# Node values of a two-layer graph kernel: one stacked product turned back by four small ones, and an earlier low part

### What does this kernel compute?

```python
h = jnp.maximum(_layernorm(x, axis=-1), 0.0)
# second layer; K = 16 node values, W1: 128 x 16, W2: 16 x 128 x 128, b: 16 x 128
node = h @ W1
hw = jnp.einsum('nc,kcf->nkf', h, W2)
x = jnp.einsum('nk,nkf->nf', node, hw)
x = adj @ x
x = x + node @ b
x_out = x_before + relu(x)
```

### What does the change do?

The node values are made once, stacked: at rows 0, 32 and 64 of `ps_node_t` stands the same sum. ScalarE copies the three into `node_three` (rounded to fp32r), and VectorE replaces the second by the low part. Four products then turn the stack back: a tile of `node_three` (96 rows) as weights against `back_sum` (96 x 16, identities at rows 0 and 32 and zeros elsewhere), which gives the node-major sum of high and low part. ScalarE copies it to `node`; VectorE's `tensor_reduce` goes. `node_low` moves ahead of `prep_ln` and the last combine of the group. `variance` has 5 instructions in place of 6, and `ln_scales` loses a copy.

```diff
@@ -142,7 +142,8 @@
         ln2 = sb("ln2", [P, G, 2])
         w1_hi = sb("w1_hi", [P, P], F32R)
         w1_lo = sb("w1_lo", [P, P], F32R)
-        w1_both = sb("w1_both", [P, 2 * K], F32R)
+
+        back_sum = sb("back_sum", [3 * ROOM, K], F32R)
 
 
         with ExitStack() as early:
@@ -285,6 +286,7 @@
         s_node = sem("node_copied")
         s_node_t = sem("node_t_copied")
         s_node_lo = sem("node_t_low_ready")
+        s_node_back = sem("node_turned_back_in_psum")
         s_b = sem("bias_high_ready")
         s_b_lo = sem("bias_low_ready")
         s_prod = sem("mix_products_ready")
@@ -699,8 +701,12 @@
 
             early_out(0, slots[:, EARLY_SLOT, 0:CH])
             act.wait_ge(s_w, 80)
-            for dst in [w1_hi[:, r:r + K] for r in STACK] + [w1_both[:, 0:K]]:
+            for dst in [w1_hi[:, r:r + K] for r in STACK]:
                 nc.scalar.activation(dst, w1_raw[:, :], ACT.Copy).then_inc(s_w1, 1)
+            nc.scalar.activation(back_sum[:, :], ident[0:3 * ROOM, P - K:P], ACT.Copy).then_inc(s_w1, 1)
+            act.wait_ge(s_w1, len(STACK) + 1)
+            for r in STACK[:2]:
+                nc.scalar.activation(back_sum[r:r + K, :], ident[r:r + K, r:r + K], ACT.Copy).then_inc(s_w1, 1)
             nc.scalar.activation(b_three[:, :], b_raw[:, :], ACT.Copy).then_inc(s_b, 1)
             def roots(q, h):
                 act.wait_ge(s_rows, sums_until(q, h))
@@ -798,6 +804,10 @@
                 nc.scalar.activation(node_three[:, bass.ds(g * CH, CH)], ps_node_t[0:3 * ROOM, :],
                                      ACT.Copy).then_inc(s_node_t, 1)
 
+            def copy_node(g, par):
+                act.wait_ge(s_node_back, g + 1)
+                nc.scalar.activation(node[:, par, :], ps_node[:, 0:G * K], ACT.Copy).then_inc(s_node, 1)
+
             def products(g, par, t, first=False):
                 idx = g * G + t
                 if not first:
@@ -844,6 +854,8 @@
                 if more > 0:
                     copy_node_t(g + 1)
                 products(g, par, 3, first)
+                if more > 0:
+                    copy_node(g + 1, 1 - par)
 
 
             act.wait_ge(s_done, 1)
@@ -869,6 +881,7 @@
             std(1)
             copy_node_t(0)
             leave_psum(6)
+            copy_node(0, 0)
             act.wait_ge(s_evac, 3)
             act.wait_ge(s_evacv, 2)
             group(0, 0, first=True, slot_used=False)
@@ -924,10 +937,12 @@
                 total_, gap, sq, var = tmp[:, 1, 0:n], tmp[:, 2, 0:n], tmp[:, 3, 0:n], tmp[:, 4, 0:n]
                 step.inc(nc.vector.tensor_tensor(total_, st[:, 0:n, 1], st[:, 0:n, 4], ALU.add))
                 step.inc(nc.vector.tensor_tensor(gap, st[:, 0:n, 1], st[:, 0:n, 4], ALU.subtract))
-                then(nc.vector.tensor_tensor(sq, st[:, 0:n, 2], st[:, 0:n, 5], ALU.add), step)
-                then(nc.vector.tensor_scalar(sq, sq, 1.0 / F, EPS, ALU.mult, ALU.add), step)
-                then(nc.vector.tensor_tensor(gap, gap, gap, ALU.mult), step)
-                return nc.vector.scalar_tensor_tensor(out=var, in0=gap, scalar=0.25, in1=sq, op0=ALU.mult, op1=ALU.add)
+                then(nc.vector.scalar_tensor_tensor(out=sq, in0=st[:, 0:n, 2], scalar=F * EPS, in1=st[:, 0:n, 5],
+                                                    op0=ALU.add, op1=ALU.add), step)
+                then(nc.vector.scalar_tensor_tensor(out=gap, in0=gap, scalar=0.25, in1=gap, op0=ALU.mult,
+                                                    op1=ALU.mult), step)
+                return nc.vector.scalar_tensor_tensor(out=var, in0=sq, scalar=1.0 / F, in1=gap, op0=ALU.mult,
+                                                      op1=ALU.add)
 
             def inverse_root(square, rt, dst, s, step):
 
@@ -939,9 +954,8 @@
                      step)
 
             def ln_scales(n, dst, step):
-                inverse_root(tmp[:, 4, 0:n], tmp[:, 0, 0:n], tmp[:, 2, 0:n], tmp[:, 3, 0:n], step)
-                rstd = tmp[:, 2, 0:n]
-                step.inc(nc.vector.tensor_copy(dst[:, 0:n, 0], rstd))
+                rstd = dst[:, 0:n, 0]
+                inverse_root(tmp[:, 4, 0:n], tmp[:, 0, 0:n], rstd, tmp[:, 3, 0:n], step)
                 return nc.vector.scalar_tensor_tensor(out=dst[:, 0:n, 1], in0=tmp[:, 1, 0:n], scalar=-0.5, in1=rstd,
                                                       op0=ALU.mult, op1=ALU.mult)
 
@@ -1084,8 +1098,8 @@
                                             ALU.subtract).then_inc(s_w2_lo, 1)
 
             def weights_low():
-                dve.wait_ge(s_w1, len(STACK) + 1)
-                for dst in [w1_lo[:, r:r + K] for r in STACK] + [w1_both[:, K:2 * K]]:
+                dve.wait_ge(s_w1, len(STACK))
+                for dst in [w1_lo[:, r:r + K] for r in STACK]:
                     nc.vector.tensor_tensor(dst, w1_raw[:, :], w1_hi[:, 0:K].bitcast(F32),
                                             ALU.subtract).then_inc(s_w1_lo, 1)
                 dve.wait_ge(s_b, 1)
@@ -1169,13 +1183,6 @@
                 nc.vector.tensor_tensor(h2_lo[par][:, :], ps_t[:, :], h2_hi[par][:, :].bitcast(F32),
                                         ALU.subtract).then_inc(s_h2t_lo, 1)
 
-            def copy_node(g, par):
-                dve.wait_ge(s_nodeps, g + 1)
-                nc.vector.tensor_reduce(
-                    out=node[:, par, :].rearrange("p (t k) -> p t k", t=G),
-                    in_=ps_node[:, 0:G * 2 * K].rearrange("p (t h k) -> p t k h", t=G, h=2),
-                    axis=mybir.AxisListType.X, op=ALU.add).then_inc(s_node, 1)
-
             def node_low(g):
                 dve.wait_ge(s_node_t, g + 1)
                 mine = node_three[LOW, bass.ds(g * CH, CH)]
@@ -1223,15 +1230,13 @@
                 if more > 1:
                     prep_var(g + 2, step)
                 combine(g, par, 2, step, first)
+                if more == 0:
+                    unit_low(0, 0)
                 if more > 0:
-                    copy_node(g + 1, 1 - par)
-                else:
-                    unit_low(0, 0)
+                    node_low(g + 1)
                 if more > 1:
                     prep_ln(g + 2, step)
                 combine(g, par, 3, step, first)
-                if more > 0:
-                    node_low(g + 1)
 
             split_w2()
             prep_x1(0, v)
@@ -1245,7 +1250,6 @@
             prep_lo(0, 0)
             prep_var(1, v)
             prep_ln(1, v)
-            copy_node(0, 0)
             node_low(0)
             group(0, 0, v, first=True)
 
@@ -1393,16 +1397,20 @@
                     ins = nc.tensor.transpose(tile(ps_t, t), tile(h2, t), ident[:, :])
                 ins.then_inc(s_tr, 1)
 
-            def nodes(g, par, more=True):
+            def nodes(g, par):
+                pe.wait_ge(s_h2t_lo, g + 1)
+                three(ps_node_t[:, :], (w1_hi[:, :], w1_lo[:, :]),
+                      (h2_hi[par][:, :], h2_lo[par][:, :])).then_inc(s_nodeps, 1)
+
+            def nodes_back(g, more=True):
+
                 if more:
                     pe.wait_ge(s_x1, g + 2)
-                pe.wait_ge(s_h2t_lo, g + 1)
-                h = (h2_hi[par][:, :], h2_lo[par][:, :])
+                pe.wait_ge(s_node_lo, g + 1)
                 for t in range(G):
-                    dst = ps_node[:, t * 2 * K:(t + 1) * 2 * K]
-                    nc.tensor.matmul(dst, tile(h[0], t), w1_both[:, :], start=True, stop=False)
-                    nc.tensor.matmul(dst, tile(h[1], t), w1_both[:, :], start=False, stop=True)
-                three(ps_node_t[:, :], (w1_hi[:, :], w1_lo[:, :]), h).then_inc(s_nodeps, 1)
+                    ins = nc.tensor.matmul(ps_node[:, t * K:(t + 1) * K], node_three[:, bass.ds(g * CH + t * P, P)],
+                                           back_sum[:, :], start=True, stop=True)
+                ins.then_inc(s_node_back, 1)
 
             def mix_products(g, par, t, first=False):
                 for q in range(Q):
@@ -1468,13 +1476,15 @@
                 mix_products(g, par, 2)
                 last_chunk(*LAST_AT.get((g, 2), (0, 0)))
                 if more > 0:
-                    nodes(g + 1, 1 - par, more > 1)
+                    nodes(g + 1, 1 - par)
                 else:
                     pe.wait_ge(s_bank[3], g * G + 2)
                     open_chunk(NM, 0)
                     unit_by_high(0, 0, 0, first=True)
                 mix_products(g, par, 3)
                 last_chunk(*LAST_AT.get((g, 3), (0, 0)))
+                if more > 0:
+                    nodes_back(g + 1, more > 1)
 
 
 
@@ -1501,9 +1511,12 @@
                 if c == 5:
                     pe.wait_ge(s_pg, 2)
                     transposes(0, first=True)
-            pe.wait_ge(s_w1_lo, len(STACK) + 1)
-            last_chunk(0, FIRST)
+            pe.wait_ge(s_w1_lo, len(STACK))
+            pe.wait_ge(s_w1, len(STACK) + 3)
+            last_chunk(0, FIRST // 2)
             nodes(0, 0)
+            last_chunk(FIRST // 2, FIRST)
```

(1 more changed line is left out.)

### What did one profiled run look like?

How to read it: one execution, slowest core, us unless ns; L and a number is a source line. 1 busy time by engine, 2 the same in 40 slices (tenths; PEclk the granted TensorE clock), 3 DMA queues, 4 the chain that set the end, 5 groups by cost and what they waited for, 6 DMA issues and landing times.

```text
span 566.7 us, 6656 instructions
## 1 busy us (share of the span) xinstructions
PE 528.6 (93%) x2012; PEld 358.9 (63%) x2012; DVE 447.3 (79%) x797; ACT 320.6 (57%) x552; POOL 100.5 (18%) x116
## 2 busy tenths in 40 slices
PE   0777999999999999999999999888999999999997
PEld 0333344444445767777777778765888878888885
DVE  4474967777889696958988899787788888888885
ACT  1445223322238556567776778675767767667663
POOL 0000000000000000025565766886000000000000
PEclk9988999999999999999999999899999999999999
DMA  8999979999999698700000000027999999999930
GB/s 343 425 416 428 419 290 414 412 409 412 415 404 325 246 427 357 312 1 1 0 3 0 2 1 2 0 79 293 360 382 373 382 385 377 388 377 383 360 136 25
DMA packets 29405, 152.51 MB, mean 269 GB/s; under 512 B 3088, under 2 KB 7360, under 8 KB 15936
## 3 DMA queue, kind: packets, MB, share of 16 engines
q1 hardware_dynamic: 24624, 148.91, 66.4%
q10 hardware_dynamic: 4752, 3.24, 1.8%
HBM read 150.04 MB, written 2.10 MB: 268 GB/s over the span
## 4 chain that ended last, share of the span: by engine, by line
PE 66%; DMA 13%; POOL 7%; DVE 5%; issue 4%; ACT 2%; SPq 2%; POOLq 0%; DVEq 0%; ACTq 0%
PE ps L1448 19%; PE ps L1324 13%; PE ps L1454 10%; DMA slots<-adj_h 6%; PE ps L1304 5%; PE ps L1306 5%; PE ps L1305 5%; DMA strips<-adj_t 4%; POOL accs L629 4%; PE ps L1431 3%; DMA slots<-adj 3%; POOL accs L631 2%; POOL mixed_lo L640 1%; SPq L506 1%; PE ps L1299 1%
## 5 line engine op out<-in xcount | busy, mean ns | idle before, releaser
L1213 DVE TENSOR_TENSOR adj_lo<-units,adj_hi 128x2048 fp32r<-128x2048 f32 x64 | 149.3, 2338 | 31.2 <-ACT adj_hi L821 31.2
L821 ACT ACTIVATE adj_hi<-units 128x2048 fp32r<-128x2048 f32 x64 | 122.7, 1922 | 53.7 <-PE ps L1454 53.7
L1324 PE MATMUL ps<-strips,feat 128*128 128x512 f32 x248 | 118.5, 628 | 9.8 <-ACT feat L678 7.0
L1448 PE MATMUL ps<-adj_hi,mixed_hi 128*128 128x512 f32 x256 | 100.6, 393 | 2.4 <-ACT adj_hi L821 2.4
L1448 PE MATMUL ps<-adj_hi,mixed_lo 128*128 128x512 f32 x256 | 99.8, 390 | 0.0
L629 POOL TENSOR_TENSOR accs<-accs,prods 128x512 f32<-128x512 f32 x32 | 45.3, 1416 | 285.9 <-DVE accs L1203 285.9
L1324 PEld LDWEIGHTS ps<-strips,feat 128*128 128x128 f32 x248 | 49.0, 201 | 69.5 <-issue 64.6
L810 ACT ACTIVATE prods<-ps,node 128x128 f32<-128x128 f32 x256 | 69.9, 389 | 13.8 <-PE ps L1306 13.1
L1454 PE MATMUL ps<-adj_lo,mixed_hi 128*128 128x512 f32 x256 | 70.9, 399 | 1.5 <-DVE adj_lo L1213 1.5
L1001 DVE TENSOR_TENSOR part<-part,strips 128x3072 f32<-128x3072 f32 (+6 forms) x26 | 56.4, 2168 | 2.6 <-DMA strips<-adj_t 1.2
L732 ACT ACTIVATE slots<-slots 128x512 f32<-128x512 f32 (+3 forms) x24 | 25.3, 1053 | 57.8 <-DMA slots<-adj 57.5
(11 more groups left out here) (144 smaller groups left out, 642.4 us busy)
## 6 DMA issues: line engine op xcount, KB each, us to landing
units<-adj_u SPq DMA_DIRECT2D x64, 1024.0 KB, 5.6
slots<-adj_u SPq DMA_DIRECT2D x15, 1024.0 KB, 10.8
slots<-adj_h SPq DMA_DIRECT2D x24, 512.0 KB, 14.4
strips<-adj_t SPq DMA_DIRECT2D x5, 1536.0 KB, 13.0
slots<-adj SPq DMA_DIRECT2D x4, 1536.0 KB, 15.8
strips<-adj_t SPq DMA_DIRECT2D x3, 1792.0 KB, 20.0
strips<-adj_t SPq DMA_DIRECT2D x4, 1280.0 KB, 14.6
slots<-adj SPq DMA_DIRECT2D x4, 1024.0 KB, 18.9
```

Source lines behind the costliest of these rows:

```text
L821: nc.scalar.activation(adj_hi[u % 2][:, :], unit[u], ACT.Copy).then_inc(s_hi, 1)
L1213: nc.vector.tensor_tensor(adj_lo[u % 2][:, :], unit[u], adj_hi[u % 2][:, :].bitcast(F32), ALU.subtract).then_inc(s_lo, 1)
L1324: return nc.tensor.matmul(dst, feat[:, k, :], chunk_of(k, c), start=start, stop=False)
L1448: nc.tensor.matmul(out_bank[h][:, :], m, adj_hi[u % 2][:, j * CH:(j + 1) * CH], start=False, stop=False)
```

### What were the times without the change?

| what | before |
|---|---|
| median of 3 runs | 567.76 us (567.58 to 569.54) |
| the profiled execution's own time, and its span | 568.54 us, 566.7 us |
| PE busy | 528.6 us (93%) |
| DVE busy | 447.3 us (79%) |
| ACT busy | 320.6 us (57%) |
| POOL busy | 100.5 us (18%) |
| TensorE clock granted, mean over the span | 0.988 |
| chain that ended last | PE 66%, DMA 13%, POOL 7%, DVE 5% |

### Did it help?

Run time went down by 1.0%.

The kernel takes 562.18 us (median of 4 runs, 561.54 to 562.38) against 568.27 us before (4 runs, 567.58 to 569.54): the ratio is 0.9898, with a 95% interval of 0.9872 to 0.9924. The profiled execution took 562.29 us with a span of 560.5 us, 6.2 us less than the 566.7 us of before.

A forecast was written before the change was run, and what follows sets the result against it. In the mixing stage TensorE and VectorE were both taken as near their limit. About 0.8 us in each of five full groups (4.0 us) plus 0.7 us from groups 5 and 6 gave 567.8 - 4.7 = 563.1 us, range 560.6 to 566.4.

The forecast's parts named there:

- the two terms of the sum: Mixing stage: about 0.8 us in each of five full groups, 4.0 us, plus 0.7 us in all from groups 5 and 6.
- Both TensorE and VectorE are close to their limit: Mixing stage: of a 17.60 us group TensorE is busy throughout, VectorE 15.55 us; both loads must fall, and both do.
- About 0.8 us in each of the five full groups, 4.0 us: Mixing stage: what each full group was to lose from lighter TensorE and VectorE loads, 4.0 us over five.
- TensorE's term of 0.6 to 0.8 us: Node products: old eight with stall 1.44 us, new four 0.60 us plus perhaps 0.24 us stall; 0.6 to 0.8 us saved a group.
- or half of it: Mix bank: TensorE's 0.44 us wait a group for VectorE may go, wholly or by half.
- 0.7 us in all from groups 5 and 6, where VectorE sets the pace: Mixing stage, groups 5 and 6: VectorE sets the pace, and 0.7 us in all is gained.
- The stage behind is TensorE's and starts that much earlier: Stage after the mixing: bound by TensorE, it starts earlier by what the mixing stage gains.
- some 0.75 us: VectorE, per group: a 0.283 us reduce, a 128x4 instruction of about 0.36 us and a shorter copy go.
- part of that hold: Scales chain: its 1.074 us second instruction, likely held by GpSimd's adds, is partly relieved by the low part moved ahead.
- The rival: Group edges: longer node-value chain makes TensorE and ScalarE wait, 1.2 us in eight groups against 0.8 won; 571 us; slower: 0.05.

The follow-up runs named there:

- the move in group 6 alone: Kernel before, with VectorE making the low part of `h2` ahead of group 6's second combine, not behind it: 566.91 us, ratio 0.9985.

### Why the prediction's total was right and two of its terms were not

The forecast was 563.1 us (560.6 to 566.4), and 562.18 us was measured. The forecast gain was 4.7 us, the measured one 6.1 us. The direction held, and the time lies inside the range, but in part by luck: of the two terms of the sum one was too large by 1.5 us and the other too small by 2.8 us.

**Main cause.** The kernel is 6.2 us shorter in the traces for two reasons. An interval here is the time from the transposes of one group of 512 nodes to those of the next; a mix bank is a PSUM bank that TensorE fills with mix columns and VectorE or ScalarE must empty before TensorE can use it again. In the five intervals with first-layer products, VectorE's way to giving a mix bank free went from 11.52 to 10.97 us and TensorE had less to do meanwhile, so that a full interval went from 17.68 to 17.15 us; 2.5 us in all. In group 6 VectorE had come late to the low part of `h2`, TensorE stood 1.84 us for it and then ran at half its clock for about 3 us; after the change this stall is gone, and the stretch that holds it is 3.4 us shorter. It was gone with the stacked product alone too (22.70 us in place of 26.09 for that stretch), and shrank to 1.19 us with VectorE's shorter layer-norm chains alone. With the stacked product TensorE waits 1.4 to 1.6 us in group 5 instead, and the clock stays at 1.00 there. Where only the order of two jobs of VectorE was changed in group 6 of the old kernel, that stretch shrank by 3.3 us, which shows the second cause at its place.

**"Both TensorE and VectorE are close to their limit": both loads must fall for a group to shorten, and both do.** Half right. With only the node products changed, both loads fell, TensorE's by some 0.47 us and VectorE's by 0.7 us of busy time, and still the interval stayed at 17.68 us: VectorE's way to the mix bank stayed at 11.51 us, since the low part of the node values (0.68 us) had moved into it, and TensorE's wait there rose from 0.44 to 0.90 us. With only the layer-norm chains shortened, those waits went and the interval was 17.39 us, though TensorE's work was what it had been. With both it is 17.15 us. So what counts is VectorE's way to the bank and not its busy time, and TensorE's smaller work pays only once that way is shorter. In whole times the parts took off 1.8 us and 2.3 us, the whole 5.9 to 6.1 us.

**"About 0.8 us in each of the five full groups, 4.0 us."** Too much: 0.5 us each, 2.5 us. The step that failed is TensorE's term of 0.6 to 0.8 us. TensorE's work fell by 0.47 us (17.21 us busy in place of 17.68 with the node products alone changed). The prediction counted a gap of 0.24 us ahead of the eight old products as gone. That gap belongs to whatever follows the fp32 products of the first layer, and it now stands ahead of the stacked product. The four new products took 0.77 us, where 0.60 us, or 0.84 us with a gap, were put down. And the wait at the mix bank, which was to vanish "or half of it", fell only from 0.44 to 0.37 us. Even where it vanished, with the chains alone, the interval lost 0.29 us and not 0.44, as TensorE's matmuls had been busy through a good part of that wait of the weight loads.

**"0.7 us in all from groups 5 and 6, where VectorE sets the pace."** Far too little: 3.5 us. The pace was named rightly, but what a late VectorE costs was counted as its own time alone. The stall of 1.84 us and the loss of 1.5 us to the half clock behind it were both in the trace of the kernel before, and were left out. The two misses, 1.5 us too much and 2.8 us too little, cancelled in part.

**"The stage behind is TensorE's and starts that much earlier."** It held here: from the first wait for `adj_hi` to the end the kernel took 188.24 us, 187.99 before. It need not hold, as the move in group 6 alone shows (told below).

**VectorE loses "some 0.75 us", and "part of that hold" by GpSimd's adds passes behind the low part.** Right in kind, and larger: VectorE's busy time in an interval fell by 1.1 to 1.2 us, because the scales' second instruction fell from 1.08 to 0.43 us beside the work that was taken away. That did not shorten VectorE's way to the mix bank, into which the low part had moved; the 0.55 us there match what the shorter chains lost, 0.21 us in the variance (its six instructions took 1.29 us, the five take 1.08 us) and 0.35 us in the scales. With the low part put behind the scales, the second instruction took 1.27 us again. ScalarE took the new copy without strain, 12.87 us busy in place of 12.75 us. The Trainium skill, SBUF — State Buffer, section "Who interferes with whom", has one rule for this: VectorE and GpSimd share a port pair as an exclusive lock. The traces agree: the held instruction ended 0.02 us after GpSimd's add did. By the same page of the Trainium skill an operation waits for the whole of the other's instruction; here a 128x4 `scalar_tensor_tensor`, a form that took 0.16 us while GpSimd stood still, took 1.08 us.

**The rival: a longer chain to the node values makes TensorE wait at every group's edge, 571 us.** It happened here in two places only, a wait of 0.66 us at the first group and one of 1.4 us in group 5 (idle time ahead of the weight load), which has no first-layer products to cover the chain. But it was close: with the low part behind the layer-norm scales, TensorE waited 1.7 us in every interval with first-layer products, 3.88 us in group 5, and the kernel took 571.57 us. So the order of VectorE's small work is what keeps the stacked product from being a loss. What remains open is how much of the 3.4 us in group 6 reaches the end of the kernel in every run. With only the order of two jobs of VectorE changed in group 6, the stretch lost 3.3 us and the time fell by 1.4 us (ratio 0.9985, 0.9959 to 1.001, so that no gain is shown); in its trace 1.65 us were left at the end, and a later wait of 2.46 us in place of 1.66 us, with a second fall of the clock to 0.53, stands where the rest was lost. The same move on top of the shorter chains brought 1.7 us by the medians, which the spread leaves open. In the whole change that later wait stayed at 1.65 us and the clock at 1.00.

### What carries over to other kernels?

Where two engines are near the same period, cutting the work of the one that waits only lengthens its wait (here 0.44 to 0.90 us, and nothing won); cutting the other gives back at most the wait (here 0.29 us of an interval). Count the second engine's way to the shared buffer (here the mix bank), and not its busy time: a job moved into that way costs its full length though the sum of the work is smaller. Measure that wait and that way before and after each half. Look through the whole stage for the one group in which the tight engine stands still longest, and count with its stall the time at the lower clock behind it: here one such place gave 3.4 us, and five ordinary groups gave 2.5 us. When a value takes a longer way round, put its slowest small step first on the engine that makes it, and check the groups that have least other work to cover it.

### What was not expected of the hardware?

A single stall of 1.84 us of TensorE, in a stage where it was otherwise busy without a break, was followed by a granted clock of 0.50, the lower of its two levels (1.2 of 2.4 GHz). By the same measure, the idle time ahead of a weight load, waits of 1.19 us (the shorter chains alone), 1.39 us (the whole change), 1.59 us (the stacked product alone) and 2.08 us (at a unit of the adjacency, after the change; 2.09 us before) had no such effect in the profiled executions; one of 3.88 us did (0.50, with the low part late), and so did one of 2.90 us, in which the matmul stood 2.46 us (0.53 behind it, with only the order changed in group 6). So the length of one wait alone did not decide it. The Trainium skill, TensorE: Matmul & The Clock Gate, "Part 1: The HAM clock gate", says that the clock is set by how busy TensorE has been of late; these rows agree so far as each fall stood behind a stall. Among the 44 executions of the kernel before that ran beside the experiments, the 21 with a mean granted clock of 0.990 or more had a median of 566.8 us and the other 23 one of 568.8 us: the loss of one such fall, 1.5 us, is of the size of that difference.

A GpSimd add of 128x128 took 0.46 us beside small VectorE work and 2.38 us beside VectorE's 128x2048 subtractions. Which of GpSimd's adds fell under such a subtraction changed when the stage before was 3.3 us shorter: with only the order changed in group 6, the last add was free of it (0.46 us) and two earlier ones were not (2.42 and 2.38 us). Counted from the first wait for `adj_hi`, the last add ended 0.4 us later than before, and TensorE came 0.4 us earlier to its wait for `adj_hi` behind it, which grew from 1.66 to 2.46 us.
